# A graph kernel on one core: first group of the feed released earlier, the node statistics, the last sort and the final loads moved, and a bank cleared on VectorE

## The diff under test

- `PLAN`: the scan becomes an entry of its own (`scan`), so that the statistics of the nodes stand between the hots and the scan of chunk 0. The table of chunk 1 comes after groups 11 to 13, and TensorE's look-up of a group after `rank` now waits for `ranked`, no longer for the table. The sort of chunk 4 moves from the middle of chunk 2's steps to right behind chunk 1's steps, among groups 74 to 78; chunk 2's steps are run with 4, 4, 4, 4 and 3 groups a round.
- SyncE: `pass_on(0, 0)` comes before the second and third fill and before loads 2 to 6. `x` is loaded in four parts and a rest, each with a semaphore.
- SyncE: the final `x` and 36 of the 49 windows of `self_part` are loaded into the sort's buffers (`hot` and `count`, now one tile `sorting`), ahead of the last round's `pass_on`; the other 13 windows between the first read-backs of chunk 3 and those of chunk 4.
- The first five read-backs of chunks 3 and 4 are issued by SyncE, each as soon as its buffer is free; ScalarE issues the rest as before.
- In chunk 3 the product of zeros is replaced by a copy of zeros on VectorE, between the add of step S - 2 and the hots of step S.

```diff
+X_PART = 12
+SELF_EARLY = 36
...
-    ("count", 0), ("stats",), ("rank", 0), ("nodes",), ("feed", 0, 2), ("table", 0), ("feed", 2, 6), ("self",), ("count", 1), ("feed", 8, 3),
-    ("rank", 1), ("table", 1), ("feed", 11, 10),
...
-    ("pairs", 1, 0, 2, 51, 4), ("count", 3), ("feed", 59, 3), ("rank", 3), ("table", 3), ("pairs", 1, 2, 5, 62, 4), ("feed", 74, 5),
-    ("pairs", 2, 0, 2, 79, 4), ("count", 4), ("feed", 87, 1), ("rank", 4), ("table", 4), ("pairs", 2, 2, 5, 88, 3), ("feed", 97, 1),
+    ("count", 0), ("stats",), ("scan", 0), ("rank", 0), ("nodes",), ("feed", 0, 2), ("table", 0), ("feed", 2, 6), ("self",),
+    ("count", 1), ("scan", 1), ("feed", 8, 3), ("rank", 1), ("feed", 11, 3), ("table", 1), ("feed", 14, 7),
...
+    ("pairs", 1, 0, 2, 51, 4), ("count", 3), ("scan", 3), ("feed", 59, 3), ("rank", 3), ("table", 3), ("pairs", 1, 2, 5, 62, 4),
+    ("count", 4), ("scan", 4), ("feed", 74, 2), ("rank", 4), ("table", 4), ("feed", 76, 3),
+    ("pairs", 2, 0, 4, 79, 4), ("pairs", 2, 4, 5, 95, 3),
...
@@ SyncE, start
             load(1, 1, 1)
-            for r in range(1, CHUNKS[0] + 1):
-                fill(r, 0)
-            for k in range(2, RG):
-                load(k, k, k)
...
-            fills = CHUNKS[0] + 1
-            for k in range(RG):
+            fills = 1
+            pass_on(0, 0, True)
+            while fills < CHUNKS[0] + 1:
+                fill(fills, 0)
+                fills += 1
+            for k in range(2, RG):
+                load(k, k, k)
+            load(RG, RG, 0)
+            for k in range(1, RG):
                 pass_on(0, k, True)
@@ SyncE, end
+            sp.wait_ge(table_done, len(CHUNKS))
+            sp.wait_ge(self_saved, 16)
+            for dst, part in x_windows(fin_x):
+                sp.dma_start(dst, part).then_inc(final_loaded, 16)
+            own = self_part.rearrange("p (w r) -> p w r", r=ROW)
+            sp.dma_start(self_early, own[:, 0:SELF_EARLY, 0:FEAT]).then_inc(final_loaded, 16)
             for k in range(RG):
                 pass_on(ROUNDS - 1, k, False, last=True)
...
-            sp.wait_ge(back_sem[RG - 1], 16 * STEP_ROUNDS)
-            sp.dma_start(feed[:, 0:WINDOWS * ROW], self_part).then_inc(final_loaded, 16)
-            for dst, part in x_windows(fin_x):
-                sp.dma_start(dst, part).then_inc(final_loaded, 16)
+            def start_chunk(c):
+
+                for k in range(RG):
+                    sp.wait_ge(scattered[k], 16 * scatters(k, FIRST[c] + CHUNKS[c]))
+                for q in range(FETCH):
+                    S = STEP_ROUND[c] * RG + q
+                    sp.wait_ge(step_done, S - RG + 1)
+                    sp.dma_start(back_g[:, q:q + 1, :], ordered_g[bass.ds(S, 1), :, :].rearrange("g p r -> p g r")).then_inc(back_sem[q], 16)
+
+            start_chunk(LAST - 1)
+            sp.dma_start(self_late, own[:, SELF_EARLY:WINDOWS, 0:FEAT]).then_inc(final_loaded, 16)
+            start_chunk(LAST)
@@ TensorE, a step
-                pe.matmul(psum_sets[:, bass.ds(S % 2, 1), 0, 0:PER_BANK * (FEAT + 1)], zeros[:, 0:P], zeros[:, :],
-                          start=True, stop=False, skip_group_check=True)
+                if c == LAST - 1:
+                    pe.wait_ge(first_cleared, S - STEP_ROUND[c] * RG + 1)
+                else:
+                    pe.matmul(psum_sets[:, bass.ds(S % 2, 1), 0, 0:PER_BANK * (FEAT + 1)], zeros[:, 0:P], zeros[:, :],
+                              start=True, stop=False, skip_group_check=True)
@@ VectorE, a step, behind add_back(S - ADD_LAG)
+                if c == LAST - 1:
+                    dve.wait_ge(acc_done, S - ADD_LAG + 1)
+                    dve.tensor_copy(psum_sets[:, bass.ds(S % 2, 1), 0, 0:PER_BANK * (FEAT + 1)],
+                                    bank(CONSTS, ZERO, 1).rearrange("p (b f) -> p b f", b=1).to_broadcast([P, 1, PER_BANK * (FEAT + 1)]))\
+                       .then_inc(first_cleared, 1)
```

More of the change, by code:

```diff
@@ L561, in _ @@
                 pool.wait_ge(self_scaled, n // 2 * NW + NW)
[L562 removed]
+                pool.tensor_tensor(fin_x[:, at, :], fin_x[:, at, :], own_rows(at.start, NW), ALU.add).then_inc(pool_added, 1)
         @block.scalar
@@ L669, in start_chunk @@
                     act.wait_ge(scattered[q], 16 * scatters(q, FIRST[c] + CHUNKS[c]))
-                for q in range(FETCH):
-                    read_back(STEP_ROUND[c] * RG + q, q)
+                if c < LAST - 1:
+                    for q in range(FETCH):
+                        read_back(STEP_ROUND[c] * RG + q, q)
             def step(c, r, k):
@@ L864, in _ @@
                 if groups and groups[0] in LATE:
-                    if sorted_c is not None:
-                        pe.wait_ge(table_done, sorted_c + 1)
+                    if read_out is not None:
+                        pe.wait_ge(*read_out)
                     look_up(groups[0])
-                if what == "count":
+                if what == "scan":
                     rank_sums(at[0])
@@ L943, in count_chunk @@
                 t0, tiles = FIRST[c] * RT, CHUNKS[c] * RT
-                flat = BUCKETS * tiles
-                none = bank(CONSTS, ZERO, 1).to_broadcast([P, flat]) if c > 0 else hot[:, 0:flat]
                 for b in range(BUCKETS):
@@ L950, in count_chunk, with scan_chunk @@
                 dve.wait_ge(hots_done, (c + 1) * BUCKETS)
+            def scan_chunk(c):
+                tiles = CHUNKS[c] * RT
+                flat = BUCKETS * tiles
+                none = bank(CONSTS, ZERO, 1).to_broadcast([P, flat]) if c > 0 else hot[:, 0:flat]
                 done(dve.tensor_tensor_scan(count[:, 0:flat], hot[:, 0:flat], none, 0.0, ALU.add, ALU.max))
@@ L1180, in _ @@
                     count_chunk(at[0])
+                elif what == "scan":
+                    scan_chunk(at[0])
                 elif what == "rank":
```

70 lines of the change are left out of this document (37 added, 33 removed).

## What the kernel has to compute

```python
edge_h = concat([h[src], edge_attr], axis=1)                 # 100000 x 256
edge_m = edge_h @ a.T                                        # 100000 x 128
edge_e = exp(-leaky_relu(edge_m @ a_2[0], slope=0.2))        # one weight an edge
e_rowsum = segment_sum(edge_e, src);  e_rowsum = where(e_rowsum == 0, 1e-12, e_rowsum)
out = x + segment_sum(edge_e[:, None] * edge_m, src) / e_rowsum[:, None]
```

## Baseline

| | us |
|---|---|
| median of 3 runs (1185.28 to 1196.26) | 1186.64 |
| the profiled execution, its own time | 1189.83 |
| its span in the trace | 1188.0 |

### One profiled run, no edit

How to read it: one execution, slowest core, us unless ns; L and a number is a source line. 1 busy time by engine, 2 the same in 40 slices (tenths; PEclk the granted TensorE clock), 3 DMA queues, 4 the chain that set the end, 5 groups by cost and what they waited for, 6 DMA issues and landing times.

```text
span 1188.0 us, 21715 instructions
## 1 busy us (share of the span) xinstructions
PE 615.9 (52%) x5552; PEld 540.6 (46%) x5553; DVE 808.2 (68%) x3037; ACT 622.7 (52%) x2067; POOL 797.5 (67%) x826
## 2 busy tenths in 40 slices
PE   1052627237562154111664168761375489879986
PEld 0052617226452154111553167661264377768775
DVE  8288795887678966633547959853455749845576
ACT  1735533647553144533544248962365239978754
POOL 2407776677777777777777777777777777777002
PEclk9985759558777567555667579875576559979997
DMA  9979994999873644849887378955977439489684
GB/s 277 360 236 351 382 339 145 301 337 348 265 260 120 235 133 104 290 132 340 259 280 257 105 262 295 342 184 190 349 243 226 134 110 279 142 293 284 233 280 123
DMA packets 188501, 291.70 MB, mean 246 GB/s; under 512 B 19255, under 2 KB 125846, under 8 KB 188150
## 3 DMA queue, kind: packets, MB, share of 16 engines
q1 hardware_dynamic: 143940, 162.33, 42.3%
q10 hardware_dynamic: 19442, 75.36, 18.8%
q0 software_dynamic: 25024, 52.90, 12.5%
HBM read 159.04 MB, written 131.47 MB: 245 GB/s over the span
## 4 chain that ended last, share of the span: by engine, by line
POOL 43%; issue 15%; PE 13%; ACT 6%; DVE 4%; DMA 4%; POOLq 0%; ACTq 0%; SPq 0%; DVEq 0%
POOL ordered_rows L538 43%; PE psum L856 7%; ACT apart L691 2%; ACT feed L635 2%; DMA feed<-in_x 2%; PE psum L775 2%; PE psum L778 2%; DMA back<-ordered_rows 1%; ACT hots L695 1%; PE psum L904 1%; DMA ordered_rows<-feed,dest 1%; PE psum L843 1%; DVE junk L1091 1%; PE psum L786 1%; DVE count L952 1%
## 5 line engine op out<-in xcount | busy, mean ns | idle before, releaser
L538 POOL DMA_INDIRECT ordered_rows<-feed,dest x782 | 767.7, 982 | 280.6 <-issue 246.1
L856 PE MATMUL psum<-back,hots 128*128 128x129 f32 x2128 | 331.2, 314 | 32.7 <-DVE hots L1173 24.7
L856 PEld LDWEIGHTS psum<-back,hots 128*128 128x128 f32 x2128 | 295.5, 220 | 72.3 <-issue 70.9
L691 ACT ACTIVATE apart<-lanes,back 128x128 bf16<-128x128 bf16 x504 | 161.3, 389 | 178.4 <-PE psum L856 147.0
L824 PE MATMUL psum<-score_parts,place_hot 128*128 128x50 bf16 x2352 | 100.9, 205 | 272.3 <-DVE place_hot L1082 254.6
L635 ACT ACTIVATE feed<-feed 128x128 f32<-128x128 f32 (+1 forms) x784 | 238.6, 386 | 0.2 <-issue 0.2
L824 PEld LDWEIGHTS psum<-score_parts,place_hot 128*128 128x128 bf16 x2352 | 92.1, 110 | 282.7 <-DVE place_hot L1082 263.3
L1082 DVE TENSOR_SCALAR place_hot<-place_rows,lane 128x1024 bf16<-128x1024 bf16 (+1 forms) x98 | 49.2, 502 | 206.2 <-SPq L403 204.3
L1091 DVE SCALAR_TENSOR_TENSOR junk<-feed,psum 128x128 bf16<-128x128 f32 x784 | 170.0, 282 | 0.0
L627 ACT ACTIVATE feed<-leaky 128x8 f32<-128x8 f32 (+1 forms) x98 | 20.4, 208 | 264.4 <-DVE leaky L1114 264.4
L1149 DVE TENSOR_TENSOR acc<-acc,psum 128x387 f32 (+1 forms) x119 | 66.0, 555 | 51.5 <-PE psum L856 44.6
(11 more groups left out here) (157 smaller groups left out, 701.3 us busy)
## 6 DMA issues: line engine op xcount, KB each, us to landing
ordered_rows<-empty SPq DMA_DIRECT2D x19, 3696.0 KB, 17.7
back<-ordered_rows ACTq DMA_DIRECT2D x133, 528.0 KB, 4.8
feed<-in_edge_attr SPq DMA_DIRECT2D x97, 512.0 KB, 5.3
place_rows<-places SPq DMA_DIRECT2D x98, 256.0 KB, 8.3
ordered_rows<-feed,dest POOLq DMA_INDIRECT x782
self_part<-acc ACTq DMA_DIRECT2D x1, 3234.0 KB, 14.3
feed<-self_part SPq DMA_DIRECT2D x1, 3234.0 KB
out<-feed SPq DMA_DIRECT2D x6, 448.0 KB
```

Source lines behind the costliest of these rows:

```text
L538: pool.indirect_dma_start(out=ordered, out_offset=bass.IndirectOffsetOnAxis(ap=dest[:, n:n + 1], axis=0), in_=feed[:, n * ROW:(n + 1) * RO ...
L691: act.activation(apart[:, v * P:(v + 1) * P], lanes[:, :], ACT.Abs, bias=tags[:, u, PLACE:PLACE + 1], scale=-1.0).then_inc(apart_done, 1)
L856: last = pe.matmul(psum[:, bass.ds(outs[u], FEAT + 1)], hots[:, hot_buffer(k) * GT + u, :], back[:, n:n + FEAT + 1], start=False, stop=u = ...
```

## Forecast, written ahead of the run

GpSimd's scatters were taken as the bound, so only the head, the tail or GpSimd's idle time counted. Head 15.7 plus tail 17.2 gave 32.9 us off the median 1186.64: 1153.7 us, range 1138 to 1168.

## Measured

Faster: a run takes 2.8% less time than it did.

The kernel after takes 1155.73 us (median of 4 runs, 1152.41 to 1158.56) beside 1188.0 for the kernel before in the same session (4 runs, 1185.28 to 1196.26): a ratio of 0.9716, 95% interval 0.9659 to 0.9773. The forecast was 1153.7, with a range of 1138 to 1168. The profiled execution took 1157.21, its span is 1155.5; the forecast of the span was 1155.1.

A forecast was written before the change was run, and what follows sets the result against it.

The forecast's parts named there:

- the first term: Tail, chunk 4: read-backs issued from SyncE soon after the last scatter lands, 7.9 us earlier.
- The final loads' 6.8: Tail, last stage: it starts when `kept` is ready, without waiting for the loads, 6.8 us gained.
- The clock's 2.5: Last stage: TensorE no longer stands still before it, so the first five units at full clock take 2.5 us less.
- Chunk 3: Tail: first hots 5.5 us earlier, then 24 steps each 0.15 us shorter without the product of zeros.
- The clear's 3.6 us: Chunk 3's steps: VectorE clears in place of the product of zeros, 2.1 us a step, 3.6 us saved in all.
- the wait for its own add 0.1: Chunk 3's step sum: VectorE waits 0.1 us for its add before the clear, within 2.2 us a step.
- the 66: Head: first scatter near 66 us, its start 21.2 us earlier than before.
- The hold before group 8: Head: VectorE waits 15 to 18 us for SyncE, until near 114; GpSimd then stalls 10 to 15 us before scatter 89.
- The hole of DMA: Head, 70 to 92 us: DMA share 0.54; earlier groups close it, bringing group 8's `landed` 11 us earlier.
- the head gives all: Rival: DMA does not hold group 8, head gains 25.9 us, 1143.5 us in all; chance 0.15.
- Middle: Chunk 4's sort moved into VectorE's idle time: the feed stays ahead, GpSimd doesn't stall, nothing gained or lost.
- Final loads: nothing: Ahead of the last round's `pass_on`: 15 to 30 us of loads from 963, done before GpSimd reaches group 91 at 1034; no cost.

The follow-up runs named there:

- the scan's run: Kernel after with the scan of chunk 0 taking its second operand from PSUM instead of SBUF; 1158.24 us, ratio 0.9731.
- the fills' edit: Kernel after with three fills issued in round 1 instead of between round 0's groups; 1153.98 us alone, 1143.8 us with the scan's operand in PSUM too.

## Afterwards

### Why the prediction was right, and where its steps were wrong

**Tail: right as a sum, near in its terms.** Forecast 7.9 + 6.8 + 2.5 = 17.2; measured 9.6 + 6.8 + 1.1, less 0.3 in the pieces between: 17.2. That the first term came out 1.7 too small and the third 1.4 too large is luck for the sum. The forecast had chunk 4's read-backs issued 2.3 + 0.6 after the last scatter; it was 1.5. The final loads' 6.8 is exact. The clock's 2.5 was oversized. Windows of the kernel after over the start of the last stage:

```profile
1127.00:1130.00 3.00, 1.20 (x9) 0.90 (x9) 2.62 (x6) 0.48 (x1) 0.00 (x0) 0.99 0.00 0
1130.00:1132.50 2.50, 2.50 (x13) 2.42 (x13) 2.22 (x9) 1.93 (x6) 1.00 (x1) 0.50 0.00 0
1132.50:1135.00 2.50, 2.50 (x21) 2.50 (x20) 1.96 (x8) 1.56 (x5) 1.00 (x1) 0.83 0.00 0
1135.00:1137.50 2.50, 2.21 (x21) 2.00 (x20) 2.50 (x11) 2.23 (x8) 1.00 (x1) 1.00 0.62 184
```

TensorE is busy for only 1.20 of the 3 us before the stage, because VectorE has the last add and the reciprocals to do, and the granted clock is at the lower level, 0.50, in the stage's first 2.5 us and full from 1135 on. In the kernel before it was at 0.50 for the first 5 us of the stage. So the slow start got shorter and did not vanish: the pause of TensorE that remains has nothing to do with the loads.

**Chunk 3: right in place, wrong in one term.** First hots 6.6 earlier against the last scatter (forecast 5.5). The clear's 3.6 us is about 1 at most, and no difference in time. The step that failed is "the wait for its own add 0.1": it is 0.20 in the loop and pushes the copy to 0.76 behind the add, and what is left of the wait for TensorE (0.2 to 0.5, where the sum had 0.21) fills the step up to 2.2 to 2.4.

**Head: right in the sum, wrong in the start, with some luck.** The start was forecast at 66 and came at 76.8; the text itself said that beyond 75 it would be wrong. The step that failed is what the lock between VectorE and GpSimd does to the start, which was left out of the 66. The Trainium skill, "SBUF — State Buffer", section "Who interferes with whom", was read there as costing up to 9 us, and the sum took nothing, because the wait before group 8 would swallow it. The size and the cover turned out true: the scan stretched the multiplications by 9.9 us (24.25 against 14.31), the first scatter of the run without its second operand came 8.0 earlier, and the end did not move. The trace of before could not show it, as there the multiplications lay where VectorE was idle. The way it was to cost time turned out wrong. The multiplications were not pushed onto the 50 rank products, which start at 52.93, behind their end at 51.70, and their own lateness cost nothing, as the row sums were there 15 us before VectorE took them up. What I missed is that VectorE pays too: its own small instructions were stretched, 10.2 us in all, and that is what delayed the start. The luck is in the size of the cover: with a start another 9 us later (the run with the old place of group 0) group 11 came 8.5 later. And the earlier trace rows, on which the rule was read, is 50 hots of 0.13 us in a row, not one instruction of 6.62: GpSimd's scatter stood through the whole row of them.

**The hold before group 8: right in size, for the stated reason.** `place_hot` at 114.8 (forecast near 114); VectorE's wait 7.6 in place of 15 to 18 and GpSimd's stall 4.5 in place of 10 to 15, since the start had eaten the difference. With the start repaired VectorE waits 15.0, of which 6.5 are before group 6 already, and GpSimd stalls 10.7. The hole of DMA, priced at 11 us by share and bytes, closed as forecast, and group 11 came 16.0 earlier (15.7), with 5.3 of them from the table, where 4.7 were forecast. The rival "the head gives all" fell with the scan's run: the start 8 us earlier, the end no earlier. It took the fills' edit besides to get those microseconds.

**Middle: right for GpSimd, but the two edits hang together.** No stall of GpSimd between groups 12 and 97; around the moved sort (groups 74 to 97) the least slack of the feed is 29.7 us, at group 76. The moved sort starved nobody. But the prediction priced it by its own work alone. Its worth is in what it allows: the final loads can stand in front of the last places, and though VectorE waits 20.4 us for them, chunk 2's steps are over before chunk 3's first read-back has landed (its first hots still wait 2.39 for it). In its old place with the same loads it costs 20 us, with the loads elsewhere 2.7. The forecast priced the final loads and the sort's place apart, and "Final loads: nothing" holds only because the sort is early.

### What to carry to other kernels

An edit's worth is read from what it is combined with: here the scan's operand and the later fills gained nothing that could be told one by one and 12 us together, and the early place of the sort was worth 20 us with the early loads and 3 with the loads elsewhere. So test a suspected bound from both sides: a start 8 us earlier gained nothing and one 9 us later lost nearly all of it, which says that two limits coincide, and then move both. Before VectorE's long work is moved over GpSimd's arithmetic, look at the operands of both: one operand moved from SBUF to PSUM gave GpSimd 10 us and the first scatter 8 us back, and the scan took 11.76 us as before. And when a queue issues loads far ahead of need, check what stands behind them in that queue.

### What the runs showed of the hardware

- The lock goes both ways. A scan of VectorE with both operands in SBUF (11.8 us) held GpSimd's seven multiplications of 128x896 float32 from 14.48 to 24.25 us; with one operand in PSUM it did not. In return, while GpSimd multiplied, VectorE's instructions on 50 elements with all operands in SBUF, one or two, took 1.47 to 2.08 us in place of 0.19 to 0.26, and a `place_hot` 2.34 in place of 0.49, while the one with an operand in PSUM (L1003) kept 0.21. One copy of 50 elements escaped: in the run with the scan's operand in PSUM it took 0.28 at 37.35, in the middle of the multiplications, for a reason that no run shows. I had expected VectorE's own instructions to be the unharmed side.
- A wait of VectorE for its own preceding instruction by semaphore showed as 0.20 us idle in the loop of the steps, twice what I had put down, and as 0.03 in the straight run of small instructions of the sort (42.43 + 0.19 to 42.65 in the run with the scan's operand in PSUM); what makes the difference is not shown. The copy of 387 float32 from PSUM to PSUM took 0.57, the same as the add of that width.
- SyncE's issue of five loads of `x` took 9.62 us in the kernel after, 15.08 in the run with the late sort, and 28.57 beside chunk 3's read-backs: an issue that is short in one place blocks its queue three times as long in another.
